# Where GpSimd makes the low parts of the next sequence: all of them, between two normalisations

**Profiler page.** One profiled execution on the slowest core, in us unless ns is written; L12 is line 12 of the kernel. 1 busy time (PEld: TensorE's weight loads), 2 busy tenths in 40 slices (PEclk: granted clock), 3 DMA queues, 4 the chain that ended last, 5 costly groups with the idle time before them and its releaser, 6 DMA issues. The chain is left out here.

```text
span 3002.8 us, 75839 instructions
## 1 busy us (share of the span) xinstructions
PE 2948.3 (98%) x25480; PEld 2576.8 (86%) x25480; DVE 2266.5 (75%) x3346; ACT 1852.1 (62%) x5622; POOL 1432.5 (48%) x980
## 2 busy tenths in 40 slices
PE   7999999999999999999999999999999979999999
PEld 6888888888888888788888888888888868888888
DVE  6777777777777777788888888888888856566664
ACT  6666666666666666677776777777777733332322
POOL 4555555555555555655555555555555531111110
PEclk9999999999999999999999999999999989999999
DMA  8787888888888888888888888888888841112211
GB/s 243 235 245 241 245 244 243 244 245 244 243 244 244 245 244 242 274 259 256 256 256 255 256 254 255 260 256 253 257 256 254 250 138 56 56 63 66 67 56 36
DMA packets 475244, 640.80 MB, mean 213 GB/s; under 512 B 58944, under 2 KB 405952, under 8 KB 474944
## 3 DMA queue, kind: packets, MB, share of 16 engines
q1 hardware_dynamic: 473824, 639.96, 70.5%
q10 hardware_dynamic: 1376, 0.27, 0.1%
HBM read 338.57 MB, written 301.47 MB: 213 GB/s over the span
## 5 line engine op out<-in xcount | busy, mean ns | idle before, releaser
L634 POOL TENSOR_TENSOR at_probs<-at_probs,at_row_inv 128x1024 f32<-128x1024 f32 x512 | 969.6, 1894 | 1037.0 <-DVE at_row_inv L835 1036.7
L683 ACT ACTIVATE at_probs<-at_ps_s,at_neg_max 128x256 f32<-128x256 f32 x2048 | 940.5, 474 | 171.7 <-DVE at_neg_max L808 154.1
L808 DVE TENSOR_REDUCE at_neg_max<-at_ps_s 128x4 f32<-128x1024 f32 x512 | 624.8, 1220 | 194.7 <-PE at_ps_s L981 191.0
L827 DVE STREAM_TRANSPOSE at_blocks<-at_probs 128x1024 f32<-128x1024 f32 x512 | 630.2, 1231 | 2.0 <-POOL at_probs L634 1.7
L1000 PE MATMUL at_ps_o<-at_probs_t,at_v 128*64 128x256 f32 x4096 | 500.4, 386 | 3.3 <-DMA at_probs_t<-at_turns 3.3
L736 ACT ACTIVATE at_qk_hi<-at_ps_qk 128x512 fp32r<-128x512 f32 x512 | 305.9, 597 | 304.0 <-PE at_ps_s L981 184.7
L913 PE MATMUL at_ps_qk<-at_h_hi,w_hi 128*128 128x256 f32 x1536 | 427.6, 301 | 11.3 <-ACT at_h_hi L706 4.9
L683 ACT ACTIVATION_READ_ACCUMULATOR at_probs<-at_ps_s,at_neg_max 128x1 f32 x2048 | 423.0, 207 | 1.1 <-issue 1.1
L1000 PEld LDWEIGHTS at_ps_o<-at_probs_t,at_v 128*64 128x64 f32 x4096 | 272.0, 137 | 150.1 <-issue 4.1
L913 PE MATMUL at_ps_qk<-at_h_hi,w_lo 128*128 128x256 f32 x1536 | 396.5, 280 | 0.0
L913 PEld LDWEIGHTS at_ps_qk<-at_h_hi,w_hi 128*128 128x128 f32 x1536 | 289.0, 188 | 117.4 <-issue 104.9
(11 more groups left out here) (110 smaller groups left out, 6620.0 us busy)
## 6 DMA issues: line engine op xcount, KB each, us to landing
at_turns<-at_blocks SPq DMA_DIRECT2D x2048, 128.0 KB, 2.5
at_probs_t<-at_turns SPq DMA_DIRECT2D x512, 512.0 KB, 4.4
at_xt<-in_x SPq DMA_DIRECT2D x32, 256.0 KB, 5.2
at_xres<-in_x SPq DMA_DIRECT2D x32, 256.0 KB, 3.1
after_self_attention<-at_yout SPq DMA_DIRECT2D x32, 256.0 KB, 2.6
at_xt<-after_self_attention SPq DMA_DIRECT2D x32, 256.0 KB, 5.5
at_xres<-after_self_attention SPq DMA_DIRECT2D x32, 256.0 KB, 3.5
after_cross_attention<-at_yout SPq DMA_DIRECT2D x32, 256.0 KB, 2.5
```

The lines of the kernel that those rows point to most:

```text
L634: pool.tensor_tensor(tile, tile, scale, ALU.mult).then_inc(probs_ready, 1)
L683: last = act.activation(probs[:, slot % 2, h, t], scores[:, slot % 2, h, t], ACT.Exp, bias=neg_max[:, slot % 2, i:i + 1], accum_out=row_su ...
L808: nc.vector.tensor_reduce(neg_max[:, slot].rearrange("p (h t) -> p h t", h=2), scores[:, slot], AX_X, ALU.max, negate=True).then_inc(neg_m ...
L827: nc.vector.transpose(blocks[:, slot].rearrange("p (j a q) -> p a j q", j=QUADS, q=QUAD), probs[:, slot].rearrange("p h t (k j q) -> p (h ...
```

**Starting point.**

- median of 3 runs: 3004.51 us (2999.59 to 3005.87)
- profiled execution: 3004.63 us, span 3002.8 us, clock 0.995
- TensorE busy: 2948.3 us (98%)
- VectorE busy: 2266.5 us (75%)
- ScalarE busy: 1852.1 us (62%)
- GpSimd busy: 1432.5 us (48%)
- L634 POOL, 512 normalisations: 969.6 us busy, 1894 ns each, 1037.0 us idle ahead of them, for `at_row_inv` of DVE
- L913 PE, products with `at_h_lo`: 1.7 us idle ahead of all 1536, 1.6 of it for POOL

**Reference program.**

```python
h = _ln(x, g1, be1)
x = _attn(h, h, Wq1, Wk1, Wv1, Wo1, bo1) + x
h = _ln(x, g2, be2)
x = _attn(h, context, Wq2, Wk2, Wv2, Wo2, bo2) + x
h = _ln(x, g3, be3)
y = h @ Wp + bp
a, gate = (y[..., :FF_HID], y[..., FF_HID:])
x = a * gelu(gate) @ W2 + b2 + x
# _attn: q, k, v = x @ Wq, ctx @ Wk, ctx @ Wv; softmax(q k^T / 8) v, then @ Wo + bo
```

**Modification.** GpSimd makes `h_lo`, the 64x256 piece of the context that VectorE made, and `c_lo`, in this order, and does so in step 6 between its first and its second normalisation. It waits for its own `h_lo` ahead of the piece, and for the piece ahead of `c_lo`. VectorE's operation is gone. In the self stage only `h_lo` moves.

```diff
             def low_context(local):
 
                 pool.wait_ge(c_hi_ready, local + 1)
+                pool.wait_ge(h_ready, local + n + 1)
+                pool.tensor_tensor(c_hi[64:P, 1], c_t[64:P, 1], c_hi[64:P, 1].bitcast(F32),
+                                   ALU.subtract).then_inc(c_packed_ready, 1)
+                pool.wait_ge(c_packed_ready, local + 1)
                 pool.tensor_tensor(c_lo[:], c_t[:, 0], c_hi[:, 0].bitcast(F32), ALU.subtract).then_inc(c_lo_ready, 1)
...
             def step(b, p, part, stage):
-                for pair in (p, p + 1):
-                    if alive(part, pair, NORMED):
-                        normalise(b, pair)
+                if alive(part, p, NORMED):
+                    normalise(b, p)
+                if ahead(part, stage) and p == 6:
+                    low_h(b + 1)
+                    if stage_ahead(part, stage) == CROSS:
+                        low_context(b + 1 - n)
+                if alive(part, p + 1, NORMED):
+                    normalise(b, p + 1)
...
-                if ahead(part, stage) and p == 6:
-                    low_h(b + 1)
-                    if stage_ahead(part, stage) == CROSS:
-                        low_context(b + 1 - n)
...
-            def low_context(local):
-
-                dve.wait_ge(c_hi_ready, local + 1)
-                nc.vector.tensor_tensor(c_hi[64:P, 1], c_t[64:P, 1], c_hi[64:P, 1].bitcast(F32),
-                                        ALU.subtract).then_inc(c_packed_ready, 1)
-
...
-                if ahead(part, stage) and p == 6 and stage_ahead(part, stage) == CROSS:
-                    low_context(b + 1 - n)
```

**Outcome.** Run time stayed within half a per cent, down by 0.33%.

The changed kernel takes 2994.74 us against 3005.08 for the kernel before: 10.3 us less, ratio 0.9967 with a 95% interval of 0.9958 to 0.9976. It is faster, by 0.33%.

What follows compares the result with a forecast made beforehand. TensorE sets the time, held in the cross stage by the first transpose's start. 0.04 us for each of 31 sequences, 1 us, with the self stage made about -2 us: 3002.5 us, 8 in 10 between 2993 and 3012.

Steps and rivals of the forecast that it cites:

- The path that it named: Cross stage: GpSimd's three subtractions, then second normalisation, then VectorE's transpose, then the projections' low part; transpose 0.04 us earlier per sequence.
- What bounds the kernel: TensorE, busy 98%; in the cross stage it waits 0.24 us per sequence for the projections' low part behind VectorE's transpose.
- What VectorE gains: Cross stage: without the 64x256 piece VectorE comes to the transpose about 0.8 us earlier, but GpSimd fills that gap.
- The term that failed: GpSimd's cross-stage chain: 0.92 us for the piece, priced as the 128x256 one, and 0.92 for the context's low part.
- the 5.12 summed: GpSimd's cross-stage chain: low part of x 1.27 us, two subtractions 0.92 each, 0.08 between operations, normalisation 1.89.
- What TensorE gains by early operands: Cross stage: last operand ready at 2041.84 instead of 2042.45; TensorE gains some 0.15 us, mostly waited again.
- The self stage: Only one subtraction moves; the delayed normalisation still ends before its transpose; TensorE's whole wait there was 1.6 us.
- The strongest way to the slow side: GpSimd's chain 0.3 us longer than summed: every cross sequence waits that much more for the transpose, 3014 us.

Runs made afterwards that it cites:

- the small addition: Changed kernel plus one tiny 128x2 GpSimd addition between the context's low part and the second normalisation, result tile allocated last: 2998.89 us, ratio 0.9991.

**Why the sum was too small: the direction right, one price wrong.**

The prediction expected a gain of about 2 us, with the outcome within 0.2% as the likeliest; it was 10.3 us, or 0.33%. The path that it named is the one that the runs show, and the price of one term on it was too high.

**The main cause of the gain.** The length of a cross sequence is set in its first step (step 0), by the later of two things: TensorE's operands, and VectorE's first transpose, that of the tile from GpSimd's second normalisation, behind which the low part of the projections stands that TensorE waits for. The change took the 64x256 piece off VectorE and let GpSimd make all low parts ahead of its second normalisation, and it brought both things forward: TensorE's last product ahead of the wait by 0.38 us (3.83 instead of 4.21 us after its first product of the step), the transpose by 0.31 us (2.34 instead of 2.65 us). The transpose was the later one before and after, so its 0.31 us are what the sequence became shorter (36.91 to 36.59 us), which in 28 sequences makes 8.8 of the 10.3 us. The operands had to come forward too, as by these numbers they would otherwise have been the later ones (4.21 us and 0.12 to the next product, against 4.22 us). With 0.14 us added on GpSimd ahead of the second normalisation the cross sequence became 0.16 us longer (2998.89 against 2994.74 us), and with the 64x256 piece left out on both engines it was 0.35 us shorter (2988.38 us). In both, TensorE came to the last product ahead of the wait as early as in the changed kernel (3.83 to 3.84 us), and to the product behind it after 4.37 and 3.95 us, against 4.22 us. These two show that the normalised tile holds the transpose after the change, and that the transpose then holds the kernel.

**What bounds the kernel.** The prediction said that TensorE's wait for that low part, 0.24 us a sequence, ties the cross stage to the start of the transpose. Right as long as TensorE's operands are not later still, and shown by both runs above.

**What VectorE gains.** It said that VectorE, rid of the piece, would come to the transpose 0.8 us earlier, and that GpSimd would fill the gap with three subtractions ahead of the normalisation. VectorE began the subtraction ahead of the transpose 0.85 us earlier (1.23 instead of 2.08 us after TensorE's first product of the step) and then waited 0.42 us for GpSimd's tile. Right.

**The term that failed: 0.92 us for each of GpSimd's two 256-wide subtractions, the piece and the context's low part.** It was read from the kernel before, where the context's low part ran beside VectorE's piece. Without that neighbour they took 0.74 and 0.73 us, 0.37 us less together. That the neighbour was the reason shows where only the order was changed and the piece stayed on VectorE: the same subtraction of the context's low part, with no piece beside it, took 0.73 us. The step between the low part of x and the piece cost 0.15 us, not 0.08. Together GpSimd's chain, from the start of the low part of x to the end of the normalisation, took 4.82 us instead of the 5.12 summed, so the transpose came 0.31 us earlier instead of 0.04. The change had taken away the very wait that stood in the price.

**Why the price was too high.** In the kernel before, VectorE's piece (1.33 us for 256 columns) ended 0.28 us after GpSimd's subtraction, and GpSimd's next one was 0.19 us longer than alone. With the new order and the piece left on VectorE, the piece began beside a normalisation of 1.89 us, took 2.13 us, and again ended 0.28 us after it; the kernel took 3025.35 us. At the first cross sequence of that kernel the piece began under a GpSimd subtraction of 0.73 us, ended 0.28 us after it and took 0.57 us, and GpSimd's two normalisations, the first of which began under the piece, took 0.19 us more together than elsewhere. So the piece waited each time for the GpSimd operation that was running, and the next GpSimd operation waited for the piece. The Trainium skill, "SBUF — State Buffer", section "SBUF: two separate sides", states this as an exclusive lock on the port pair that VectorE and GpSimd share: a VectorE operation with two SBUF inputs and a GpSimd operation that reads SBUF cannot hold it together, and the later one to start waits for the whole instruction of the other. The three durations of the piece (0.57, 1.33 and 2.13 us) agree.

**What TensorE gains by early operands.** The prediction expected 0.15 us, mostly waited again for the same low part. It was 0.38 us, of which 0.08 was waited again (TensorE's gap grew from 0.31 to 0.39 us); the rest stayed, as the transpose had moved as well. The context's low part gave 0.20 us of it, near the estimate. The other 0.18 us the prediction did not count: VectorE, rid of the piece, also made the low part of the attention output 0.85 us earlier, and TensorE no longer waited for it ahead of the output projection. That neither half is enough shows in the two halves alone: the piece moved with the order kept took 3015.03 us, as TensorE waited for the operands of the context, and the order alone 3025.35 us, as TensorE waited up to 0.8 us for VectorE's piece.

**The self stage.** The prediction's sum leaves it about 1 us. A self sequence took 37.64 us before and after; about 1 us was won in the first two sequences, and 0.8 us of it was lost again at the change to the cross stage.

**The strongest way to the slow side.** It was a GpSimd chain 0.3 us longer than summed. The chain was 0.3 us shorter, and the slope it assumed, one to one, is about what the small addition showed: 0.14 us on GpSimd, 0.16 us a sequence.

**What to carry to other kernels.**

A duration read beside a neighbour on a shared port can hold a wait for that neighbour; when the change takes the neighbour away, price the operation as it runs alone, and look for a VectorE operation with two SBUF inputs whose end follows GpSimd's by a constant. When an engine is freed ahead of a join, add up the other side of the join as well: it sets how much of the gain is left. Move an operation and its order together when each half alone puts a wait into the same step.

**What the hardware showed that was not expected.**

The duration of one VectorE operation was set by the GpSimd operation beside it: the 64x256 subtraction took 1.33 us beside a GpSimd subtraction of 1.27 us, 2.13 us beside a normalisation of 1.89 us and 0.57 us where GpSimd's subtraction was nearly over, and ended 0.28 us after GpSimd all three times. VectorE's maxima, which read PSUM (1.19 to 1.23 us), and its transposes, which read one SBUF tile (1.20 to 1.25 us), kept their durations beside GpSimd in all kernels. The Trainium skill, "SBUF — State Buffer", section "Who interferes with whom", states that a VectorE instruction with at most one SBUF input, outside the two-port modes, does not contend with GpSimd; these rows agree.

An unused tile of 8 bytes, allocated early, made the kernel 22 us faster by the medians (2972.94 against 2994.74 us), and about 18 us by the ratios to the kernel before (0.9908 against 0.9967); either is more than the change did. In the trace it is the output projection that became shorter (280 to 276 ns busy a product): it has 48 products a sequence, so 0.35 us of a self sequence is 7 ns for each. Of its SBUF operands only the high and low parts of the attention output had moved. Operands of other products had moved too, without such an effect: the products of probabilities and values kept their 385 ns, and those of the scores stayed within 1 ns (278 to 304). Which address rule stands behind it was not tried and stays open. It also means that an experiment that adds a tile must put it behind all others, or be compared with a kernel that has the tile alone.
